# Neighbour sums by wide products: 101 chunks in eight groups, and unrolled SAGE rounds

## The chip, the core and the metric

The kernel runs on one core of one Trainium2 chip. The metric is the device time of one execution in microseconds. Before the change it is 2930.33 us in the median of three runs (2929.45 to 2930.36).

## What is computed

The reference takes 3125 nodes with 16 features and 103,125 directed edges, sorted by receiver. First an encode-process-decode graph network with 64-wide node and edge states: an edge and a node encoder, two message rounds, a decoder, a residual and a layer norm. Then two SAGE layers over the same edges, a residual and a layer norm. The change is about the SAGE part and its two sums over the neighbours:

```python
def _sage_conv(x, edge_index, W_l, b, W_r, num_nodes):
    src, dst = (edge_index[0], edge_index[1])
    msg_sum = segment_sum(x[src], dst, num_segments=num_nodes)
    deg = segment_sum(ones(...), dst, num_segments=num_nodes)
    agg = msg_sum / maximum(deg, 1.0)[:, None]
    return agg @ W_l + b + x @ W_r
h = relu(_sage_conv(x, edge_index, W1_l, b1, W1_r, n))   # 16 -> 32
out = _sage_conv(h, edge_index, W2_l, b2, W2_r, n)       # 32 -> 16
x = layernorm(x + out)
```

## The kernel before

The edges lie in 101 chunks (`NCH`) of 1024. As the receivers are sorted, a chunk's receivers fall into a window of 38 nodes (`WIN`) that begins at a base kept in `base_i`. The nodes lie in 7 blocks (`NB`) of 512.

The program runs through these stages: node phase 0, edge phase 0, node phase 1, edge phase 1, node phase 2 (with the decoder and the first layer norm), the first neighbour-sum pass (p = 2), the rounds of SAGE layer one, the second pass (p = 3), and the last rounds, which do SAGE layer two with the final layer norm. A flag computed from the data chooses between this path and a general one for edges that are not as local; the general one does not run here.

Edge phase 1 counts, for each chunk, how many edges lead from each of the 3125 senders to each of the 38 receivers of its window. These counts are a [128, 950] bf16 matrix: 25 blocks (`HI`) of 128 senders, each with 38 columns. They go to `pairs_dram`, laid out as (chunk, partition, 950), so that the load of one chunk is one block of 243.2 KB.

A pass then needs no gather. For each chunk TensorE (`weigh`) multiplies 25 times a 48-column weight (the node rows of 128 senders, split into three bf16 parts) with 38 columns of the counts, all 25 accumulated in one PSUM bank, the banks `ps_zt[0]` and `ps_zt[1]` in turn. SP loads the chunks into four buffers (`load_pairs`), three chunks ahead, each after the product that read its buffer before. VectorE (`add_sums`) loads the window's base into a register (`value_load`), waits for the product (`seg`) and its own last add (`added`), and adds 38 columns to `agg2` at the base; TensorE may be two chunks ahead. In the first pass VectorE also computes 1 / max(degree, 1) for 125 nodes after every fourth chunk (lines 1355 and 1358). The loops run four chunks a turn, with chunks 0 to 3 and 100 outside, so these have constant indices.

Before a pass, `split_rows` splits the node rows into three bf16 parts (five steps). It waits for all of them to be there (`x1`).

`sage_round` (layer one) and `last_round` (layer two) run in loops over the 7 blocks, one block of software pipelining. In a block of layer one VectorE copies x to `x_blk`, forms the mean `aggd` and clears `agg2`; TensorE does two fp32 products of 512 columns (lines 1026 and 1027), ScalarE the relu twice (to `h_blk` and `h_fm`), TensorE four small products (each appears as two MATMULs), and VectorE copies the result twice; SP stores the rows to a table, which only the general path reads. In a block of the last rounds TensorE does a bias product and eight small ones (lines 1051 and 1052), and VectorE the layer norm: seven steps, eleven of an inverse square root, one scaling; each step waits for the one before. SP stores each block of 512 rows.

SBUF buffers such as `edge_space`, `ohe_ring` or `sweep_oh` are dead once edge phase 1 is over; `pairs_in` and `row_parts` already lie in `edge_space`.

## Time and profile before

| | |
|---|---|
| time, median of 3 runs | 2930.33 us |
| span of the profiled execution | 2910.9 us |
| TensorE busy | 2332.9 us (80%) |
| VectorE busy | 1783.9 us (61%) |
| ScalarE busy | 641.4 us (22%) |
| GpSimd busy | 1633.3 us (56%) |
| mean granted TensorE clock | 0.858 |
| DMA, mean over the span | 85 GB/s |

The profile is that of one execution. Its span runs from the first to the last instruction; the time of a run has 19.4 us more than it. The edge phases take most of it, up to about 2430 us. A granted clock of 1.00 is 2.4 GHz for TensorE, and 0.50 is 1.2 GHz. PE is TensorE's matmuls, PEld its weight loads, DVE VectorE, ACT ScalarE; a q behind an engine's name marks its instruction queue, where register loads, register arithmetic, branches and semaphore waits are done.

### The profile page before, as it was taken

What the parts mean: (1) busy time and instruction counts of PE and PEld (TensorE: products, weight loads), DVE (VectorE), ACT (ScalarE), POOL (GpSimd) and SP (SyncE); (2) the same over time, 40 slices, a digit from 0 to 9 for tenths busy, and PEclk for the clock granted to TensorE, in tenths of its full rate; (3) what the DMA queues carried; (4) which work ended last, traced back from release to release, by engine and by line L of the source; (5) the groups of instructions that cost most, each with busy time, mean ns of one, the idle gap of its engine ahead of it and who ended that gap; (6) DMA issues with size and microseconds to landing.
All of it is one profiled execution on the core that took longest, in us unless ns stands there. A gap on an engine that the chain in (4) does not pass through costs nothing.

```text
span 2910.9 us, 64107 instructions
## 1 busy us (share of the span) xinstructions
PE 2332.9 (80%) x18493; PEld 1475.0 (51%) x18493; DVE 1783.9 (61%) x5758; ACT 641.4 (22%) x1051; POOL 1633.3 (56%) x1626
## 2 busy tenths in 40 slices
PE   1679989899989898775877788777877788877786
PEld 0446656565656565543444444444444443367485
DVE  3446666666666666456777777777877774433214
ACT  0123333333333333221222222212222222100100
POOL 1067777777777777307777777777777771000000
PEclk9999999999999999757999988889998886555565
DMA  1133333333333333113443343334433330066371
GB/s 43 38 71 80 79 80 79 80 79 80 80 82 80 83 79 80 47 39 94 96 98 96 94 96 97 93 94 97 98 93 94 92 94 18 3 169 170 83 223 39
DMA packets 264161, 248.29 MB, mean 85 GB/s; under 512 B 147998, under 2 KB 187040, under 8 KB 263956
## 3 DMA queue, kind: packets, MB, share of 16 engines
q1 hardware_dynamic: 212388, 194.52, 22.6%
q0 software_dynamic: 51712, 53.06, 11.8%
q8 instruction: 26, 0.43, 0.1%
q14 instruction: 35, 0.29, 0.0%
HBM read 189.04 MB, written 58.36 MB: 85 GB/s over the span
## 4 chain that ended last, share of the span: by engine, by line
PE 26%; POOL 24%; DMA 21%; issue 15%; DVE 6%; DVEq 3%; SPq 2%; ACT 2%; POOLq 0%; ACTq 0%
POOL edge_space L555 24%; DMA edge_space<-send_tab,idx_ring 12%; DMA idx_ring<-in_src_em 7%; PE ps_pre L901 3%; PE ps_seg L925 3%; PE ps_zt L843 2%; DVEq L1326 2%; PE ps_y L861 2%; PE ps_zt L992 2%; PE ps_pre L882 1%; DMA edge_space<-pairs_dram 1%; PE ps_y L764 1%; PE ps_pre L843 1%; PE ps_pre L889 1%; PE ps_misc L861 1%
## 5 line engine op out<-in xcount | busy, mean ns | idle before, releaser
L555 POOL DMA_INDIRECT edge_space<-send_tab,idx_ring x1616 | 1620.5, 1003 | 777.3 <-issue 480.1
L667 ACT ACTIVATE h_buf<-ps_pre,packed 128x512 f32<-128x512 f32 x303 | 208.2, 687 | 935.0 <-PE ps_pre L901 599.5
L1379 DVE TENSOR_REDUCE var_buf<-sq_buf 128x8 f32<-128x520 f32 x303 | 210.4, 694 | 305.5 <-ACT sq_buf L672 304.9
L882 PE MATMUL ps_pre<-ident,edge_space 128*128 128x128 f32 x808 | 141.1, 301 | 319.4 <-DMA edge_space<-send_tab,idx_ring 318.9
L925 PEld LDWEIGHTS ps_seg<-ohe_ring,edge_space 128*64 128x64 f32 x4848 | 298.9, 149 | 187.8 <-issue 180.9
L925 PE MATMUL ps_seg<-ohe_ring,edge_space 128*64 128x64 f32 x4848 | 342.5, 240 | 0.8 <-DVE agg L1407 0.8
L882 PEld LDWEIGHTS ps_pre<-ident,edge_space 128*128 128x128 f32 x808 | 93.5, 149 | 376.4 <-DMA edge_space<-send_tab,idx_ring 280.7
L901 PE MATMUL ps_pre<-e_ring,packed 128*128 128x512 f32 x404 | 263.2, 737 | 3.0 <-ACT e_ring L678 3.0
L861 PE MATMUL ps_y<-w_bd,h_buf 128*128 128x128 f32 x1624 | 246.1, 297 | 0.0
L992 PE MATMUL ps_zt<-edge_space 128*48 128x38 bf16 x5050 | 199.7, 200 | 42.0 <-DMA edge_space<-pairs_dram 15.5
L861 PEld LDWEIGHTS ps_y<-w_bd,h_buf 128*128 128x128 f32 x1624 | 206.2, 199 | 49.0 <-issue 49.0
L992 PEld LDWEIGHTS ps_zt<-edge_space 128*48 128x48 bf16 x5050 | 192.2, 123 | 49.9 <-issue 44.4
L1319 DVE TENSOR_SCALAR edge_space<-h_buf,now_key 128x950 bf16<-128x950 f16 x404 | 196.2, 493 | 10.2 <-PE ps_zt L843 6.3
L1407 DVE TENSOR_TENSOR agg<-agg,ps_seg 128x76 f32 (+1 forms) x404 | 84.6, 209 | 182.8 <-PE ps_seg L925 107.1
L1319 DVE TENSOR_SCALAR sweep_oh<-h_buf,now_key 128x950 bf16<-128x950 f16 x404 | 188.0, 469 | 0.0
L672 ACT ACTIVATE sq_buf<-ps_y 128x512 f32<-128x512 f32 x203 | 121.2, 597 | 264.7 <-PE ps_y L861 261.0
L1390 DVE SCALAR_TENSOR_TENSOR e_ring<-ps_zt,packed,e_ring 128x512 f32<-128x512 f32 x101 | 75.8, 750 | 116.7 <-PE ps_zt L869 115.4
L1330 DVE TENSOR_TENSOR agg<-agg,ps_zt 48x38 f32 x202 | 37.7, 187 | 165.1 <-PE ps_zt L992 120.0
L1384 DVE TENSOR_TENSOR edge_space<-ps_y,rstd_buf 128x512 f32<-128x512 f32 x203 | 135.5, 688 | 5.2
L1373 DVE TENSOR_TENSOR ohe_ring<-node_iota,rel_em 128x512 f32<-128x512 f32 x202 | 137.7, 682 | 0.0
L852 PE MATMUL ps_pre<-attr_ring,packed 16*128 16x512 f32 x202 | 122.7, 689 | 10.6 <-DMA attr_ring<-in_attr_fm 10.6
L1310 DVE TENSOR_TENSOR e_ring<-node_iota,dst_em 128x1024 bf16<-128x1024 f32 x101 | 122.9, 1217 | 0.0
(193 smaller groups left out, 3165.2 us busy)
## 6 DMA issues: line engine op xcount, KB each, us to landing
edge_space<-pairs_dram SPq DMA_DIRECT2D x202, 237.5 KB, 2.9
relb_ring<-rel_dram SPq DMA_DIRECT2D x202, 228.0 KB
edge_space<-send_tab,idx_ring POOLq DMA_INDIRECT x1616
e_dram<-e_ring SPq DMA_DIRECT2D x101, 256.0 KB
e_ring<-e_dram SPq DMA_DIRECT2D x101, 256.0 KB
pairs_dram<-edge_space SPq DMA_DIRECT2D x101, 237.5 KB
prw_ring<-recv_parts SPq DMA_DIRECT2D x404, 14.2 KB
attr_ring<-in_attr_fm SPq DMA_DIRECT2D x101, 32.0 KB
```

Source lines behind the costliest of these rows:

```text
L555: nc.gpsimd.indirect_dma_start(out=ring[u][:, t, :], out_offset=None, in_=tab, in_offset=bass.IndirectOffsetOnAxis(ap=idx_ring[u][:, t:t + ...
L667: nc.scalar.activation(h_buf[i], ps_pre[i][:, :], ACT.Silu, bias=bias).then_inc(h, 1)
L861: last = mm(y_bank(i, u)[:, j * P:(j + 1) * P], h_buf[i][:, j * P:(j + 1) * P], w1_bd[w][:, :], start=False, stop=j == J - 1)
L882: last = mm(ps_pre[1][:, j * P:(j + 1) * P], ring[u][:, 2 * j:2 * j + 2, :].rearrange("p t d -> p (t d)"), ident[:, :], is_transpose=ring ...
L901: mm(ps_pre[1][:, :], w_e[p][:, :], e[:, :], start=False, stop=True).then_inc(s["blk_pre"], 1)
L925: last = mm(ps_seg[at:at + rows, 2 * hf * WCOLS:(2 * hf + 1) * WCOLS], z, ohe_ring[u][:, t, :], start=j == 0, stop=j == J - 1)
L992: last = mm(ps_zt[u % 2][0:PROWS, 0:WIN], parts_flat[:, hi * PROWS:(hi + 1) * PROWS], pairs_in[u][:, hi * WIN:(hi + 1) * WIN], start=hi == ...
L1310: v.tensor_tensor(lo_oh[q], bc(node_iota[:, 0:P].unsqueeze(1), [P, TILES, P]), bc(lo_em[:, bass.ds(c * TILES, TILES)].unsqueeze(2), [P, TI ...
L1319: ins = v.tensor_scalar(pair_oh[g][:, i, :], pair_iota, now_key[q][:, t:t + 1], None, ALU.is_equal)
L1373: v.tensor_tensor(ohe_ring[u][:, :, :], bc(node_iota[:, 0:WCOLS].unsqueeze(1), [P, TILES, WCOLS]), bc(rel_em[:, bass.ds(c * TILES, TILES)] ...
L1379: v.tensor_reduce(out=var_buf[:, i, :], in_=sq_buf[i][:, :, :], axis=AX.X, op=ALU.add).then_inc(done, 1)
L1384: v.tensor_tensor(z[:, :, :], y_bank(i, u)[:, :].rearrange("p (t d) -> p t d", d=D), bc(rstd_buf[:, i, :].unsqueeze(2), [P, TILES, D]), AL ...
```

## The change

The counts of a pass are handled in 8 groups (`SPANS`) of 13 chunks, the last of 10.

- `pairs_dram` is laid out as (partition, chunk, 950), so a partition's row of one group is one run of 13 x 1900 bytes; the runs of neighbouring partitions begin 101 x 1900 bytes apart. Edge phase 1 stores a chunk as 128 pieces of 1900 bytes.
- The dead edge buffers are now parts of one allocation (`arena`), in which three whole groups fit (`pairs_in`). One DMA loads one group.
- The first three groups are loaded right after edge phase 1. Pass two begins with the last three groups of pass one, which are still there, and loads the other five (`ORDER`).
- A product is 25 matmuls for the whole group, 494 columns (13 windows of 38, 950 apart), into one bank. VectorE then adds the 13 windows one by one, with a register load each as before, and in pass one computes 1 / max(degree, 1) for 391 nodes after each group.
- The passes and the SAGE rounds are unrolled, so that indices, wait values and addresses other than the window's are constants.
- SAGE layer one reads x and h in place (no `x_blk`, no `h_blk`), has two `aggd` buffers and two PSUM banks, does one relu a block, and clears `agg2` in seven fills behind the rounds. The table is stored only on the general path.
- The last rounds put all 28 tiles in one bank: one bias product of 448 columns, 28 tiles' products with h, then 28 with the mean, one layer norm over [128, 28, 16], one store of 3584 rows.

The diff, cut to its core:

```diff
-SHARE = -(-N_NODES // (NCH // 4))
-LOADS = 4
+SPAN = 13
+SETS = 3
+SPANS = [range(c, min(c + SPAN, NCH)) for c in range(0, NCH, SPAN)]
+NT = NB * NBLK // P
+SHARE = -(-N_NODES // len(SPANS))
...
-        pairs_dram = dram("pairs_dram", (NCH, P, PAIRS), bf16)
+        pairs_dram = dram("pairs_dram", (P, NCH, PAIRS), bf16)
...
+        ORDER = [list(range(len(SPANS))), list(range(len(SPANS) - SETS, len(SPANS))) + list(range(len(SPANS) - SETS))]
...
             def load_pairs(p):
                 s = PH[p]
...
+                if p == 2:
+                    sp.wait_ge(edges_done[1], 1)
+                for n in range(SETS if p == 3 else 0, len(SPANS)):
+                    g, u, loads = set_in(p, n)
+                    wait(sp, s["seg"], n + 1 - SETS)
+                    cs = SPANS[g]
+                    sp.dma_start(pairs_in[u][:, 0:len(cs), :], pairs_dram[:, cs[0]:cs[-1] + 1, :]
+                                 ).then_inc(s[f"in{u}"], 16)
...
-            def weigh(s, c, u):
-                wait_all(pe, IDENT, (s["added"], c - 1), counts_in(s, c, u))
-                for hi in range(HI):
-                    last = mm(ps_zt[u % 2][0:PROWS, 0:WIN], parts_flat[:, hi * PROWS:(hi + 1) * PROWS],
-                              pairs_in[u][:, hi * WIN:(hi + 1) * WIN], start=hi == 0, stop=hi == HI - 1)
-                last.then_inc(s["seg"], 1)
+            def weigh(p):
+                s = PH[p]
+                pe.wait_ge(s["table"], 5)
+                for n in range(len(SPANS)):
+                    g, u, loads = set_in(p, n)
+                    cs = SPANS[g]
+                    wait(pe, s["added"], sum(len(SPANS[ORDER[p - 2][m]]) for m in range(n - 1)))
+                    wait(pe, s[f"in{u}"], 16 * loads)
+                    for hi in range(HI):
+                        last = mm(ps_zt[n % 2][0:PROWS, 0:len(cs) * WIN].rearrange("p (c w) -> p c w", w=WIN),
+                                  parts_flat[:, hi * PROWS:(hi + 1) * PROWS],
+                                  pairs_in[u][:, 0:len(cs), hi * WIN:(hi + 1) * WIN], start=hi == 0, stop=hi == HI - 1)
+                    last.then_inc(s["seg"], 1)
...
+            def sage_first(b):
...
+                wait(pe, nd["h"], b - 1)
+                pe.wait_ge(nd["aggd"], b + 1)
+                mm(y, s_w1r[:, :], x1_fm[:, cols], start=True, stop=False)
+                mm(y, s_w1l[:, :], aggd[b % 2][:, :], start=False, stop=True).then_inc(nd["pre"], 1)
...
+            for b in range(NB + 1):
+                if b < NB:
+                    sage_first(b)
+                if b:
+                    sage_second(b - 1)
...
+            nd = ND[4]
+            mm(ps_y[0][:, 0:NT * D_NODE], ones[0:1, :], bc(s_b2.unsqueeze(1), [1, NB, J * D_NODE]),
+               start=True, stop=False)
+            for t in range(NT):
+                mm(ps_y[0][:, t * D_NODE:(t + 1) * D_NODE], h_fm[:, t * P:(t + 1) * P], s_w2r[:, :],
+                   start=False, stop=False)
+            for b in range(NB):
+                pe.wait_ge(nd["aggd"], b + 1)
+                for j in range(J):
+                    t = b * J + j
+                    last = mm(ps_y[0][:, t * D_NODE:(t + 1) * D_NODE], aggd[b % 2][:, j * P:(j + 1) * P], eyes,
+                              start=False, stop=t == NT - 1)
+                last.then_inc(nd["parts"], 1)
...
+            def add_sums(p):
+                s = PH[p]
+                done = 0
+                for n in range(len(SPANS)):
+                    g, _, _ = set_in(p, n)
+                    for i, c in enumerate(SPANS[g]):
+                        at = dve.value_load(base_i[0:1, 2 * c:2 * c + 1], min_val=0, max_val=N_NODES - 1)
+                        dve.wait_ge(s["seg"], n + 1)
+                        wait(dve, s["added"], done)
+                        tgt = agg2[0:PROWS, bass.ds(at, WIN)]
+                        v.tensor_tensor(tgt, tgt, ps_zt[n % 2][0:PROWS, i * WIN:(i + 1) * WIN],
+                                        ALU.add).then_inc(s["added"], 1)
+                        done += 1
+                    if p == 2:
+                        cols = slice(n * SHARE, (n + 1) * SHARE)
+                        v.tensor_scalar(rdeg[:, cols], agg[0:PROWS, 1, cols], 1.0, None,
+                                        ALU.max).then_inc(s["inverted"], 1)
+                        dve.wait_ge(s["inverted"], n + 1)
+                        v.reciprocal(rdeg[:, cols], rdeg[:, cols])
...
+            nd = ND[3]
+            dve.wait_ge(st["consts"], 1)
+            for b in range(NB + 1):
+                if b < NB:
+                    wait(dve, nd["pre"], b - 1)
+                    mean_in(nd, b)
+                if b:
+                    dve.wait_ge(nd["tab"], b)
+                    v.tensor_copy(t2_em[:, b - 1, :], ps_y[(b - 1) % 2][:, 0:J * D_NODE]).then_inc(nd["x1"], 1)
+            dve.wait_ge(nd["aggd"], NB)
+            for b in range(NB):
+                v.tensor_copy(agg2[0:PROWS, b * NBLK:(b + 1) * NBLK], bc(zero[:, :], [PROWS, NBLK])
+                              ).then_inc(nd["zeroed"], 1)
...
+            step(v.tensor_tensor(last_x, ps_y[0][:, 0:NT * D_NODE].rearrange("p (t d) -> p t d", d=D_NODE),
+                                 x1_em[:, :, :].rearrange("p b (j d) -> p (b j) d", d=D_NODE), ALU.add))
```

`set_in(p, n)` gives the n-th group of a pass, its buffer, and how many loads have gone to that buffer by then; `mean_in(nd, b)` multiplies `agg2` by `rdeg` for one block.

## Rows read from the trace of the kernel before

**Rows 1.** Busy time by stage: stretch, its us, busy us (instructions) per engine, PEclk, DMA share, GB/s.

```profile
2561.50:2685.20 123.70, 101.39 (x2525) 98.19 (x2525) 47.47 (x151) 0.00 (x0) 0.00 (x0) 0.58 0.70 193
2685.20:2736.20 51.00, 38.77 (x84) 14.91 (x84) 12.54 (x36) 8.73 (x14) 0.00 (x0) 0.50 0.04 4
...
2740.30:2851.90 111.60, 98.34 (x2525) 94.02 (x2525) 18.84 (x101) 0.00 (x0) 0.00 (x0) 0.65 0.76 217
2851.90:2910.90 59.00, 34.47 (x126) 31.16 (x126) 30.25 (x148) 0.00 (x0) 0.00 (x0) 0.50 0.04 4
```

**Rows 2.** Chain of waits, one add of pass one: start us, us, what.

```profile
2567.78 0.09 DVE agg L1330
...
2567.90 0.31 DVEq L1326
...
2568.25 0.19 DVEq L1326
...
2568.53 0.04 DVEq L1327
...
2568.62 0.02 DVEq L315
...
2568.78 0.09 DVE agg L1330
```

**Rows 3.** Timeline of pass two: start us, us, engine, operation, idle before, releaser.

```profile
2809.10 0.19 DVE L1330 TENSOR_TENSOR agg<-agg,ps_zt 48x38 f32 x1 [1.09 <-PE ps_zt L992]
```

**Rows 4.** Timeline of edge phase 1, wide bf16 products.

```profile
2396.43 1.78 PE L843 MATMUL ps_zt<-edge_space,e_ring 128*128 128x494 bf16 x8
...
2398.05 1.78 PE L843 MATMUL ps_zt<-sweep_oh,e_ring 128*128 128x494 bf16 x8
```

**Rows 5.** VectorE's queue, chunk 1 of pass one: duration ns, first to last start us.

```profile
L315 DVEq EVENT_SEMAPHORE  x1: 21/21/21, 2563.5 to 2563.5; - x1
```

**Rows 6.** Timeline of VectorE, the end of pass one.

```profile
2683.41 0.19 DVE L1330 TENSOR_TENSOR agg<-agg,ps_zt 48x38 f32 x1 [0.80 <-DVE agg L1330]
2683.71 0.22 DVE L1355 TENSOR_SCALAR n_fm<-agg  x1
2684.03 0.93 DVE L1358 RECIPROCAL n_fm<-n_fm  x1
```

**Rows 7.** Stretch of 1 us at the first loads, columns as in rows 1.

```profile
2560.00:2561.00 1.00, 0.00 (x0) 0.00 (x0) 0.95 (x2) 0.00 (x0) 0.00 (x0) 0.50 1.06 338
```

**Rows 8.** Timeline of SAGE layer one, one block.

```profile
2698.73 1.88 PE L1026 MATMUL ps_pre<-x_blk,packed 16*32 16x512 f32 x2 [1.38 <-issue]
...
2702.38 1.88 PE L1033 MATMUL ps_y<-packed,h_blk 32*128 32x16 f32 x8
...
2702.94 0.67 DVE L1515 TENSOR_TENSOR aggd<-agg,n_fm 48x512 f32 x1
2703.71 0.42 DVE L1517 COPY agg<-node_iota 48x512 f32 x1
```

**Rows 9.** Timeline at the start of pass two.

```profile
2737.78 0.63 DVE L1346 TENSOR_TENSOR edge_space<-edge_space 128x448 f32<-128x448 f32 x1
2738.44 0.39 DVE L1347 CAST edge_space<-edge_space 128x448 bf16<-128x448 f32 x1
...
2740.30 1.16 PE L992 MATMUL ps_zt<-edge_space 128*48 128x38 bf16 x25 [4.78 <-DMA edge_space<-pairs_dram]
```

**Rows 10.** Timeline of the last block.

```profile
2901.16 0.61 PE L1051 MATMUL ps_y<-packed,aggd 48*128 48x16 f32 x2
...
2901.69 0.60 PE L1052 MATMUL ps_y<-packed,h_blk 32*128 32x16 f32 x2
...
2904.47 0.22 DVE L1232 TENSOR_TENSOR xs<-ps_y,x_em 128x64 f32<-128x64 f32 x1 [1.04 <-PE ps_y L1052]
...
2908.33 0.22 DVE L1243 TENSOR_TENSOR outn<-xc,rstdn 128x64 f32<-128x64 f32 x1
```

**Rows 11.** Stretch of the last store, columns as in rows 1.

```profile
2909.60:2910.00 0.40, 0.00 (x0) 0.00 (x0) 0.00 (x0) 0.00 (x0) 0.00 (x0) 0.50 0.77 78
```

More of the change, by code:

```diff
@@ L125, in build, with part @@
         ones_bf = sb("ones_bf", [P, P], bf16)
-        node_iota = sb("node_iota", [P, NPAD])
+        set_words = SPAN * PAIRS // 2
+        arena = sb("arena", [P, SETS * set_words])
+        arena_at = [0]
+        def part(words, shape=None, dt=f32, rows=P):
+            at = arena_at[0]
+            arena_at[0] = at + words
+            assert arena_at[0] <= SETS * set_words
+            view = arena[0:rows, at:at + words]
+            return view if dt == f32 else view.bitcast(dt)
+        node_iota = part(NPAD)
         flag = sb("flag", [1, 1], i32)
         base_i = sb("base_i", [1, NCH * 2], i32)
-        dst_em = sb("dst_em", [P, NCH * TILES])
-        rel_em = sb("rel_em", [P, NCH * TILES])
+        dst_em = part(NCH * TILES)
+        rel_em = part(NCH * TILES)
         n_fm = sb("n_fm", [D, NPAD])
@@ L358, in chunk, with set_of, set_in @@
             return c + d, k + (u % 2 + d) // 2, (u + d) % 4
-        def counts_in(s, c, u):
-            return s[f"in{u}"], 4 * (c - u) + 16
+        ORDER = [list(range(len(SPANS))), list(range(len(SPANS) - SETS, len(SPANS))) + list(range(len(SPANS) - SETS))]
+        def set_of(i):
+            return (i + len(SPANS) - SETS) % SETS
+        def set_in(p, n):
+            g = ORDER[p - 2][n]
+            u = g % SETS if p == 2 else set_of(n)
+            loads = sum(1 for m in range(n + 1)
+                        if (ORDER[p - 2][m] % SETS if p == 2 else set_of(m)) == u and not (p == 3 and m < SETS))
+            return g, u, loads
         BANKS = [(0, HI0 * WIN), (HI0 * WIN, PAIRS)]
@@ L718, in _ @@
             either(2)
-            def relu_round(b, q):
+            for b in range(NB):
                 nd = ND[3]
-                if near(b, 0) is not None:
-                    wait(act, nd["tab"], value(act, b))
-                    act.wait_ge(nd["pre"], b + 1)
-                    for dst in (h_blk[:, :], h_fm[:, bass.ds(b * NBLK, NBLK)]):
-                        last = nc.scalar.activation(dst, ps_pre[0][0:D_SAGE, :], ACT.Relu, bias=s_b1[:, :])
-                    last.then_inc(nd["h"], 1)
-            block_rounds(act, 1, relu_round)
+                act.wait_ge(nd["pre"], b + 1)
+                nc.scalar.activation(h_fm[:, b * NBLK:(b + 1) * NBLK], ps_pre[b % 2][0:D_SAGE, :], ACT.Relu,
+                                     bias=s_b1[:, :]).then_inc(nd["h"], 1)
             either(3)
@@ L1040, in _ @@
             pe.wait_ge(edges_done[3], 1)
[L1042 to L1055 removed]
+            nd = ND[4]
[6 more added lines that the diff above has]
+                pe.wait_ge(nd["aggd"], b + 1)
+                for j in range(J):
+                    t = b * J + j
+                    last = mm(ps_y[0][:, t * D_NODE:(t + 1) * D_NODE], aggd[b % 2][:, j * P:(j + 1) * P], eyes,
+                              start=False, stop=t == NT - 1)
+                last.then_inc(nd["parts"], 1)
         @block.vector
@@ L1061, in _ @@
             chain = [0]
-            zero = node_iota[0:PROWS, 0:1]
+            zero = sb("zero", [PROWS, 1])
+            v.memset(zero[:, :], 0.0)
             def link(ins):
@@ L1275, in body @@
                     if decoded:
-                        wait(dve, nd["stored"], 16 * last)
                         wait(dve, nd["x1t"], last)
@@ new lines, in _, with step @@
+            dve.wait_ge(nd["aggd"], NB)
+            for b in range(NB):
+                v.tensor_copy(agg2[0:PROWS, b * NBLK:(b + 1) * NBLK], bc(zero[:, :], [PROWS, NBLK])
+                              ).then_inc(nd["zeroed"], 1)
+            dve.wait_ge(nd["zeroed"], NB)
+            either(3)
+            nd = ND[4]
+            for b in range(NB):
+                wait(dve, nd["parts"], b - 1)
+                mean_in(nd, b)
+            dve.wait_ge(nd["parts"], NB)
+            n = [0]
+            def step(ins):
+                n[0] += 1
+                ins.then_inc(nd["own"], 1)
+                dve.wait_ge(nd["own"], n[0])
@@ new lines, in _ @@
+            step(v.tensor_tensor(last_x, ps_y[0][:, 0:NT * D_NODE].rearrange("p (t d) -> p t d", d=D_NODE),
+                                 x1_em[:, :, :].rearrange("p b (j d) -> p (b j) d", d=D_NODE), ALU.add))
+            step(v.tensor_reduce(out=last_m, in_=last_x, axis=AX.X, op=ALU.add))
+            step(v.tensor_scalar(last_m, last_m, 1.0 / D_NODE, None, ALU.mult))
+            step(v.tensor_tensor(last_c, last_x, bc(last_m.unsqueeze(2), [P, NT, D_NODE]), ALU.subtract))
+            step(v.tensor_tensor(last_q, last_c, last_c, ALU.mult))
@@ L1557 @@
+            step(v.tensor_reduce(out=last_v, in_=last_q, axis=AX.X, op=ALU.add))
+            step(v.tensor_scalar(last_v, last_v, 1.0 / D_NODE, EPS, ALU.mult, ALU.add))
+            inverse_sqrt(last_r, last_v, nd["newton2"], 0, (), last_t, last_i.bitcast(i32))
+            v.tensor_tensor(outn, last_c, bc(last_r.unsqueeze(2), [P, NT, D_NODE]), ALU.mult).then_inc(nd["x1"], 1)
 IN = {
```

184 lines of the change are left out of this document (54 added, 130 removed).

## The prediction

> **What bounds the kernel now.** I first cut the span into stages with the busy time of each engine. The change leaves the two edge phases and the node phases alone but for addresses, so four stretches matter [rows 1]: the first neighbour-sum pass (123.7 us), the first SAGE stage (51.0), the second pass (111.6) and the last stage (59.0). In both passes TensorE is busy for 80 to 90% and the DMA engines for 0.70 and 0.76, so either could be taken for the bound. The chain of waits tells otherwise. Between two adds in the middle of pass one it holds nothing but VectorE's own queue [rows 2]: 0.12 us after an add starts, the register load of the window's base runs (0.31), then 0.19 of register work, an ALU_OP of line 1327, a semaphore event, an address, and the next add begins exactly 1.00 us after the last. The add itself takes 0.19. Pass two goes at the same pace, and every fourth add comes 0.28 us later, at the loop's branch (1.09 idle where the others have 0.81) [rows 3]. So 100 steps of about (3 x 1.00 + 1.28) / 4 = 1.07 make 107 of the 111.6 us; in pass one each round of four has a reciprocal besides. **The adds' queue on VectorE bounds both passes**; the products and the loads are close behind it and mostly hidden.
>
> **The products.** A group's 13 chunks now go through 25 matmuls of 494 columns instead of 325 of 38. In the edge phase eight wide bf16 matmuls (mean 475 columns) start 1.62 us before the next eight at full clock [rows 4], 0.21 us for 494 columns, so a group costs 25 x 0.21 = 5.2 us at 2.4 GHz and 10.4 at 1.2 GHz, against 13 us now at 40 ns a matmul at the lower level. This leaves the path only if the products were on it, which they are not. What it adds is a lead-in: the first add waited for 25 short matmuls (1.2 us), now for the whole first group, P = 5.2 to 10.4 us. TensorE comes out of stages at 0.50 granted clock [rows 1] and the passes averaged 0.58 and 0.65, between the levels; no row shows a wide product there, both ends are equally near, and I take the middle, **P = 7.8**. Later products need P within 13 adds and are hidden.
>
> **The adds.** Their number stays 202, each with its register load. Unrolling makes the index and both wait values constants. A chunk of the peeled, static part of the loop already shows what is then left: its queue has the load, the register work and, 0.6 us after the add of 2562.9, the semaphore event [rows 5], with no ALU_OP of line 1327 before it. That is 0.09 us less (from 2568.53 to 2568.62 in [rows 2]), so the pitch becomes 1.00 - 0.09 = **0.91 us**, with no loop branch. The bound from above is 1.00 (nothing gained but the branch).
> The Trainium skill (DMA: Bandwidth & Descriptors, Latency and other measured facts) gives about 600 ns as the floor of a register load from memory and says the compiler unrolls four times to spread it. The row has 0.31, and the measurement decides; with 0.6 the pitch would be 1.20 and the two passes would each be some 29 us longer than in my sum.
>
> **Pass two.** P + 0.1 + 100 x 0.91 + 0.2 = 7.8 + 91.3 = 99.1 us instead of 111.6: **-12.5** (ends -15 with P = 5.2, -1 with P = 10.4 and a pitch of 1.00).
>
> **Pass one.** The reciprocal goes from 25 pieces of 125 columns to 8 of 391. In the last round [rows 6] the maximum starts 0.30 after its add, takes 0.22, the reciprocal follows 0.10 later and takes 0.93; the next add's load runs meanwhile, so I put it 0.07 behind. Per column that is 7.4 ns, so 391 take 2.91, and the maximum 0.22 + 266 / 0.96 ns = 0.50 (an estimate by one column a cycle, as the 0.63 us for 448 and 0.22 for 64 columns of [rows 9, 10] suggest). From that add to the next: 0.30 + 0.50 + 0.10 + 2.91 + 0.07 = 3.88. The pass: 7.8 + 0.1 + 93 x 0.91 + 7 x 3.88 + 3.8 behind the last add = 123.5 against 123.7: **0** (ends -3 and +11). The reciprocals keep their sum and the lead-in eats what the pitch gives.
>
> **Loads.** A group is 13 x 243.2 KB = 3.16 MB. At the start of pass one, with four loads queued and TensorE idle, the engines moved 338 GB/s [rows 7], 9.4 us a group; the passes averaged 193 and 217 [rows 1], which was what the adds asked for, and 14.6 us at 217. Three groups are loaded before node phase two, whose DMA was idle, and three are kept. The load for the fourth group of pass two goes out at P and is wanted two groups of adds (23.7 us) later; each next one is wanted 11.8 us on. At 9.4 us a load none is late, at 14.6 the last lands about 4 us late. I take nothing, with +4 as the end.
>
> **Start of pass two.** The first product waited 1.4 us for a load after the last cast (2738.44 + 0.39 to 2740.30) [rows 9]; its group is now resident: **-1.4**. At pass one there was no such wait.
>
> **SAGE stage.** TensorE's work stays: 3.65 us for the two wide fp32 products of a block and 1.9 for the eight small ones [rows 8], 7 x 5.5 = 38.7. Gone are the copies of x and h, and the relu's hold on the bank. But the new VectorE order puts the mean of block b behind the copy of block b-2's result, and TensorE's next product stands behind that mean: copy 0.22 for 64 columns [rows 10], mean 0.67 [rows 8] and two semaphores, 1.1 us in five blocks, 5.5. The seven zero fills (0.42 each, 0.35 overlapped) were hidden in the round and now stand ahead of the split: 2.7. With 1.2 in front and 0.4 behind: 48.5 against 51.0, **-2.5** (ends -8, if the fills and stalls hide, and +1).
>
> **Last stage.** Blocks followed each other at 8.3 us, of which TensorE used 5 and the rest was VectorE's chain of small steps. Now: 448 bias columns (1.65, from 1.9 for 512), 28 + 28 pairs of matmuls at 0.53 [rows 10] = 29.9, then one chain. It took 4.1 us for one block (2904.47 to 2908.33 + 0.22) [rows 10]; six of its 19 steps grow from 0.22 to 0.63 [rows 9], so 6.5. In front 0.3, behind it the store: as before some 2.2, plus 196 KB more at the 78 GB/s of a store [rows 11], 2.5. Sum 0.3 + 1.65 + 29.9 + 6.5 + 2.2 + 2.5 = 43.0 against 59.0: **-16.0** (ends -30, should the denser stream get the full clock, which this 16-column work did not have (0.50, [rows 1]), and -11 if the 64-byte pieces cost double).
>
> **Sum.** -12.5 + 0 - 1.4 - 2.5 - 16.0 = -32.4. The profiled span was 2910.9; with it 2878.5. The median is 19.4 us above the span, which I keep: 2930.3 - 32.4 = **2898 us**.
>
> **Rivals.**
> - *The adds' pitch does not fall* (straight-line code must be brought in once instead of looping, or the register work after the load paces it): 1.00 instead of 0.91 on 200 steps is +18, so 2916. Against it are the static chunks [rows 5], but there are only five per pass. Chance 0.13. From a pitch of 1.07 the change gains nothing.
> - *The adds speed up much more*, because constant loads run ahead of the adds; then TensorE at the lower clock bounds, 80 us a pass and one group's adds: 88 and 94 instead of 99 and 123.5, 2857 us. Against it: in the static chunks the load still starts behind the add. Chance 0.08.
> - *Slower: the group loads bound.* They read 24.7 KB runs 191.9 KB apart, where each load had been one block. With L us a group the passes are about 28.5 + 4.8 L and 29.2 + 5 L. They leave the shadow near 225 GB/s, and the whole change breaks even at L = 20.2 us, 157 GB/s; at 140 the sum is +24, 2954 us. For it: no row shows such runs. Against it: 338 GB/s with 1.9 KB runs. Chance 0.06.
> The Trainium skill (DMA: Bandwidth & Descriptors, the table row on HBM row pitch) measured copies at 207 GB/s with rows 512 KiB apart and 103 with 4 MiB apart. At 207 the formula gives 57.7 + 9.8 x 15.3 = 208, against 222.6 for the passes of my sum: still hidden but for the late end; no run here shows such a pitch yet.
>
> **From cases to numbers.** Forecast 0.70, rivals 0.13, 0.08 and 0.06, and 0.03 for something else. The range takes the P and pitch ends, the late load and the first rival, and the better part of the last stage's ends: 2882 to 2918. 0.2% (5.9 us) is about what a measurement of this kernel can tell from no change. Faster 0.90, same 0.04, slower 0.06.
>
> **What would show it.** Right: adds 0.91 apart within a group in both passes, whatever the clock; one wait of VectorE for a product per pass, P long; no add waiting for a load; eight reciprocals of 2.9 us; a last stage near 43. Wrong: adds at 1.00 or more (first rival) or under 0.8 (second); products that wait for loads (third); a stage of the SAGE layers at more than 51 or 59 us.

## The result and the profile after

The changed kernel took **2867.26 us** (median of 4 runs, 2861.98 to 2869.23) where the kernel before took 2930.35 (4 runs, 2929.45 to 2936.53): a ratio of 0.9778 with a 95% interval of 0.9764 to 0.9792, 2.2% or 63 us faster. The forecast was 2898 with a range of 2882 to 2918. The direction was right, and VectorE's queue of adds does set the passes of the changed kernel, as forecast; but the gain is twice the size, and the time lies below the range.

The stages after, in the columns of [rows 1]. The second stretch is the SAGE stage, then pass two and the last stage (the split of 2.6 us between 2731.60 and 2734.20 is left out, as before):

```profile
core 0: us, PE busy (x) PEld busy (x) DVE busy (x) ACT busy (x) POOL busy (x), PEclk, DMA share, GB/s
2577.30:2684.10 106.80, 58.51 (x200) 24.86 (x200) 40.81 (x118) 0.00 (x0) 0.00 (x0) 0.72 0.35 142
2684.10:2731.60 47.50, 38.59 (x84) 14.82 (x84) 8.04 (x22) 4.75 (x7) 0.00 (x0) 0.50 0.00 1
2734.20:2826.30 92.10, 53.50 (x200) 23.27 (x200) 18.84 (x101) 0.00 (x0) 0.00 (x0) 0.78 0.43 172
2826.30:2863.70 37.40, 25.67 (x114) 24.70 (x114) 10.87 (x27) 0.00 (x0) 0.00 (x0) 0.50 0.06 7
```

Beside [rows 1] and the forecasts:

| stretch | before | forecast | after |
|---|---|---|---|
| pass one | 123.7 | 123.5 | 106.8 |
| SAGE stage | 51.0 | 48.5 | 47.5 |
| wait for a load at the start of pass two | 1.4 | 0 | 0 |
| pass two | 111.6 | 99.1 | 92.1 |
| last stage | 59.0 | 43.0 | 37.4 |

From the end of the first split to the end of the span it was 349.4 us (2910.9 - 2561.5) and is 286.4 (2863.7 - 2577.3): 63.0 less, the whole difference of the medians. TensorE is now busy for 55% of pass one (58.51 of 106.80) and 58% of pass two, and the DMA engines for 0.35 and 0.43: neither is near a bound.

In the chain of waits, the same step as [rows 2], an add of pass one and what follows it until the next (the gaps of 0.03 to 0.05 us between instructions are left out):

```profile
2590.68 0.19 DVE agg L1365
2590.87 0.14 DVEq L1361
...
2591.05 0.19 DVEq L1361
...
2591.27 0.02 DVEq L1361
...
2591.34 0.02 DVEq L330
...
2591.41 0.05 DVEq L1365
...
2591.51 0.18 DVE agg L1365
```

The next add comes after 0.83 us, not 0.91. The ALU_OP ahead of the semaphore event is gone, as forecast. What was not forecast stands in the second row: the chain shows only the last 0.14 us of the register load. The load takes 0.30 to 0.31, so it began 0.02 to 0.03 us behind the start of the add, where in [rows 2] it began 0.12 behind.

VectorE around a reciprocal of pass one, to be read beside [rows 6]:

```profile
2595.64 0.19 DVE L1365 TENSOR_TENSOR agg<-agg,ps_zt 48x38 f32 x1 [0.66 <-DVE agg L1365]
2595.75 0.35 DVE L1370 TENSOR_SCALAR n_fm<-agg 48x391 f32<-48x391 f32 x1
2596.14 2.59 DVE L1373 RECIPROCAL n_fm<-n_fm 48x391 f32<-48x391 f32 x1
2598.65 0.12 DVE L1365 TENSOR_TENSOR agg<-agg,ps_zt 48x38 f32 x1
2598.98 0.19 DVE L1365 TENSOR_TENSOR agg<-agg,ps_zt 48x38 f32 x1 [0.20 <-DVE agg L1365]
```

From the add to the next it is 3.01 us, forecast 3.88; and the add behind that one follows after only 0.33. The loads of both adds ran beside the reciprocal; line 1361 between the add of 2595.64 and 2599:

```profile
L1361 DVEq TENSOR_LOAD <-base_i x2: 304/306/309, 2596.2 to 2597.0; - x2
```

What VectorE and TensorE waited for (engine and line, for whom; us in total, times, longest), VectorE in pass one, then TensorE in both passes and the stage between:

```profile
DVE agg L1365 <- DVE agg L1365: 52.8, 86, 1.0
DVE agg L1365 <- PE ps_zt L1014: 12.9, 8, 8.1
...
PE ps_zt L1014 <- DVE agg L1365: 53.6, 12, 5.6
PE ps_pre L1050 <- DVE aggd L1542: 24.2, 6, 19.2
```

One wait of 8.1 us for a product is the lead-in P; the seven others put down to a product, 4.8 us together, are about as long as the gaps between other adds. From then on TensorE waits for VectorE, 53.6 us in twelve stops, and nobody for a load. Five group loads of 3087.5 KB are left in pass two, and they land a median of 10.1 us after their issue; from 2770 to 2780 us the DMA engines moved 345 GB/s.

### The profile page after: what moved, and what is told of

Its sections match the earlier page's. It is cut to its first block, busy times and chain, and to the rows that moved or that the text cites. A ratio compares the mean times of both kernels' runs of the same rounds, so it can differ in the third digit from the quotient of the medians.

```text
span 2863.7 us, 52486 instructions
## 1 busy us (share of the span) xinstructions
PE 2247.6 (78%) x13831; PEld 1331.9 (47%) x13831; DVE 1760.1 (61%) x5590; ACT 638.0 (22%) x1044; POOL 1651.3 (58%) x1626
## 4 chain that ended last, share of the span: by engine, by line
POOL 26%; PE 25%; DMA 20%; issue 16%; DVE 7%; DVEq 3%; SPq 2%; ACT 1%; POOLq 0%; ACTq 0%
POOL arena L576 26%; DMA arena<-send_tab,idx_ring 11%; DMA idx_ring<-in_src_em 7%; PE ps_pre L918 3%; PE ps_seg L942 3%; PE ps_zt L860 2%; DVEq L1361 2%; PE ps_zt L1014 2%; PE ps_y L878 2%; PE ps_pre L899 1%; PE ps_y L781 1%; PE ps_pre L860 1%; DVE agg L1365 1%; PE ps_y L860 1%; PE ps_misc L878 1%
## 5 line engine op out<-in xcount | busy, mean ns | idle before, releaser
L576 POOL DMA_INDIRECT arena<-send_tab,idx_ring x1616 | 1638.5, 1014 | 771.9 <-issue 484.3
L899 PE MATMUL ps_pre<-ident,arena 128*128 128x128 f32 x808 | 143.5, 305 | 323.9 <-DMA arena<-send_tab,idx_ring 323.6
L1349 DVE TENSOR_SCALAR arena<-h_buf,now_key 128x950 bf16<-128x950 f16 x808 | 390.1, 490 | 11.1 <-PE ps_y L860 5.6
L942 PEld LDWEIGHTS ps_seg<-arena 128*64 128x64 f32 x4848 | 300.6, 150 | 191.4 <-issue 184.4
L942 PE MATMUL ps_seg<-arena 128*64 128x64 f32 x4848 | 344.2, 240 | 0.7 <-DVE agg L1439 0.7
L918 PE MATMUL ps_pre<-arena,packed 128*128 128x512 f32 x404 | 267.9, 749 | 3.0 <-ACT arena L699 3.0
L860 PE MATMUL ps_zt<-arena 128*128 128x494 bf16 (+1 forms) x800 | 174.6, 371 | 0.0
L1014 PE MATMUL ps_zt<-arena,agg_blk 128*48 128x494 bf16 (+1 forms) x400 | 112.0, 451 | 62.9 <-DVE agg L1365 53.6
L860 PE MATMUL ps_pre<-arena 128*128 128x494 bf16 x408 | 155.7, 382 | 0.0
L860 PE MATMUL ps_y<-arena 128*128 128x456 bf16 x408 | 148.2, 363 | 0.0
L1405 DVE TENSOR_TENSOR arena<-arena 128x512 f32<-128x512 f32 x202 | 138.4, 685 | 0.0
## 6 DMA issues: line engine op xcount, KB each, us to landing
arena<-pairs_dram SPq DMA_DIRECT2D x12, 3087.5 KB, 11.0
```

The costliest lines, as they stand in the source:

```text
L576: nc.gpsimd.indirect_dma_start(out=ring[u][:, t, :], out_offset=None, in_=tab, in_offset=bass.IndirectOffsetOnAxis(ap=idx_ring[u][:, t:t + ...
L860: last = mm(pair_bank(q, bk)[:, 0:hi - lo], lo_oh[q][:, t, :], pair_oh[g][:, i, lo:hi], start=t == 0, stop=t == TILES - 1)
L899: last = mm(ps_pre[1][:, j * P:(j + 1) * P], ring[u][:, 2 * j:2 * j + 2, :].rearrange("p t d -> p (t d)"), ident[:, :], is_transpose=ring ...
L918: mm(ps_pre[1][:, :], w_e[p][:, :], e[:, :], start=False, stop=True).then_inc(s["blk_pre"], 1)
L942: last = mm(ps_seg[at:at + rows, 2 * hf * WCOLS:(2 * hf + 1) * WCOLS], z, ohe_ring[u][:, t, :], start=j == 0, stop=j == J - 1)
L1014: last = mm(ps_zt[n % 2][0:PROWS, 0:len(cs) * WIN].rearrange("p (c w) -> p c w", w=WIN), parts_flat[:, hi * PROWS:(hi + 1) * PROWS], pairs ...
```

## The experiments

Each run stands beside the kernel before on the same chip, whose median was 2918.74 us (7 runs) for experiments 1, 2, 6 and the first run of 9, 2929.86 (13) for 3, 4, 5 and 7, and 2918.97 (7) for 8, the second run of 9, and 10. The edge and node phases ahead of the passes ended between 2561 and 2581 us in the profiled executions, whichever kernel ran, so stages tell more than whole times. They are cut as above; "pass one" is from the end of the split to the end of the last reciprocal.

**1. The kernel before, again.** No edit.

> The kernel before, unchanged, profiled on the same chip as the experiments. The profile shown before had a span of 2910.9 us for a median of 2930.3, the changed kernel's 2863.7 for a run of 2865.5, and its first pass begins 15.8 us later. Theory: the four stages behind the edge phases keep 123.7, 51.0, 111.6 and 59.0 us, and only the stages in front of them differ from execution to execution; the span is then about 2 us under the time. Rival: the changed kernel's edge phases are slower by themselves, and here pass one begins near 2561 us again.

2919.66 us (one run); 123.7, 51.0, 112.1 and 57.9 us for pass one, the SAGE stage, pass two and the last stage. The stages repeat to about 1 us. Pass one began at 2570.4, so the later start in the changed kernel's profile (2577.3 beside 2561.5) is not shown to be its own. Its span was 2917.7, 2 us under its own time. So the 19.4 us that the prediction found between a span and the median were for the most part the spread of the front phases between two executions.

**2. The adds in a loop of one turn a group**, so that the load's address would come from a register.

```diff
+                    with dve.Fori(g, g + 1) as k:
                     for i, c in enumerate(SPANS[g]):
-                        at = dve.value_load(base_i[0:1, 2 * c:2 * c + 1], ...)
+                        at = dve.value_load(base_i[0:1, bass.ds(2 * (SPAN * k + i), 1)], ...)
```

> The changed kernel, but each group's adds stand in a loop of one turn, so that the address of every base load is computed from the loop's register; waits and products as they are. Theory: the 0.09 us that the forecast's pitch of 0.91 had too much is this arithmetic: adds go from 0.82 to about 0.91 apart, 186 x 0.09 = 17 us in both passes, with 16 loop entries some 20 us in all against the changed kernel. Rival: the pitch fell because straight-line code runs ahead of the adds in another way: then adds stay at 0.82 and only the loop entries cost, 5 us.

2855.84 us (2852.16 to 2856.92), ratio 0.9775, interval 0.9755 to 0.9795; pass one 107.2, pass two 93.6: the adds stayed 0.82 to 0.83 apart, and the entries of the loops cost 1.5 us in pass two. But the trace shows that the edit did not do what it was for. Line 1362 around three adds (operation, times; duration min/median/max, first to last start):

```profile
L1362 DVEq TENSOR_LOAD <-base_i x3: 297/308/314, 2601.3 to 2602.9; - x3
L1362 DVEq FUSED_REGOPS  x3: 190/190/190, 2601.6 to 2603.3; - x3
```

There is one register instruction of 190 ns a chunk, the one behind the load, and none ahead of it: a loop of one turn leaves no index arithmetic. So the theory was not tested, and the run does not speak for its rival either. The same view of the kernel before (run 1, three adds as well) shows what it should have put back:

```profile
L1326 DVEq FUSED_REGOPS  x5: 57/57/190, 2601.3 to 2603.3; - x5
...
L1326 DVEq TENSOR_LOAD <-base_i x3: 297/306/311, 2601.4 to 2603.4; - x3
```

Five register instructions for three loads, three of them of 57 ns, the first at 2601.3 where the add starts. That led to the next two runs.

**3. Register arithmetic ahead of the load**, in straight-line code. `general` is the flag that chose the branch; it is zero when the kernel runs, but the compiler can't know it.

```diff
-                        at = dve.value_load(base_i[0:1, 2 * c:2 * c + 1], ...)
+                        at = dve.value_load(base_i[0:1, bass.ds(general + 2 * c, 1)], ...)
```

> The changed kernel, straight-line adds, but the address of each base that is loaded is a sum with a register that holds zero at run time (the flag that chose the branch), so that one register instruction has to stand ahead of every load; waits stay constants. Theory: in the loop of the kernel before, a 57 ns register instruction of line 1326 ran between the add and the load (load 0.12 us after the add's start instead of 0.02 to 0.03), and that is the 0.09 us by which my pitch of 0.91 was too long. Then the pitch goes from 0.82-0.83 back to 0.91 to 0.92: pass one 106.9 + 93 x 0.09 = 115.3, pass two 92.1 + 100 x 0.09 = 101, the whole 17 us slower than the changed kernel. Rival (the earlier load comes from straight-line code itself, not from its address): pitch and passes as in the changed kernel, 107 and 92.

2887.25 us (2879.98 to 2896.44), ratio 0.9867, interval 0.9838 to 0.9896; pass one 115.5, pass two 101.4, both within 0.4 us of what was expected. Of the 100 gaps between adds in pass two 94 were 0.91 to 0.93 us. The chain, one add and its successor's load:

```profile
2790.70 0.09 DVE agg L1365
2790.79 0.03 issue
2790.82 0.30 DVEq L1361
```

The load begins 0.12 us after the add again, as in [rows 2]. **The theory held**: one register instruction of some 60 ns ahead of the load costs 0.09 us a chunk.

**4. A register value in the wait for the products.**

```diff
-                        dve.wait_ge(s["seg"], n + 1)
+                        dve.wait_ge(s["seg"], dve.to_reg(general + n + 1))
```

> The changed kernel, but the value of each add's wait on the products is a sum with the same register (one ALU instruction, as line 1327 had in the loop); the load's address is constant. Theory (the step of my prediction that took 0.09 us from this instruction): pitch 0.91 to 0.92, 17 us slower than the changed kernel, and the load again 0.02 to 0.03 us behind the add's start. Rival (the ALU instruction hides beside the add, and the whole gain of the pitch comes from elsewhere): pitch 0.82 to 0.83. If both this and the kernel with register addresses show 0.91, the two instructions together are the 0.18 us between 1.00 and 0.82.

2864.82 us (2862.84 to 2866.29), ratio 0.9781, interval 0.9759 to 0.9803; pass one 106.4, pass two 92.8. By the totals the rival is right; the trace says why that decides nothing by itself. The value is the same for a whole group, and around five adds there is one ALU_OP only:

```profile
L1362 DVEq ALU_OP  x1: 40/40/40, 2791.6 to 2791.6; - x1
```

Where it stands, the gap is 0.90 us, and 0.82 on both sides of it:

```profile
2790.15 0.19 DVE L1365 TENSOR_TENSOR agg<-agg,ps_zt 48x38 f32 x1 [0.63 <-DVE agg L1365]
2790.97 0.18 DVE L1365 TENSOR_TENSOR agg<-agg,ps_zt 48x38 f32 x1 [0.64 <-DVE agg L1365]
2791.87 0.19 DVE L1365 TENSOR_TENSOR agg<-agg,ps_zt 48x38 f32 x1 [0.71 <-DVE agg L1365]
2792.69 0.19 DVE L1365 TENSOR_TENSOR agg<-agg,ps_zt 48x38 f32 x1 [0.63 <-DVE agg L1365]
```

Pass two has six such gaps of 0.90. So an ALU_OP for the wait costs 0.08 to 0.09 us in each chunk that has one, which is what the prediction took for it. With run 3, 0.82 + 0.09 + 0.09 = 1.00 us, the pitch of the kernel before; no run put both instructions back in every chunk, so this sum is not measured as one.

**5. The kernel before, with only its adds and reciprocals in a straight line.**

```diff
-                        rounds(dve, 0, 0, lambda c, k, u: sage_body(p, c, k, u), LOADS)
+                        for c in range(NCH):
+                            sage_body(p, c, c // 2, c % 4)
```

> The kernel before with only VectorE's adds and reciprocals written out in a straight line; products stay 25 short matmuls a chunk in their loop, loads one chunk each. Theory: the adds' own queue would allow 0.82, but short products cost 25 x 40 ns = 1.0 us a chunk at the lower clock (about half that at the full one), so TensorE takes over as the bound: pass two 95 to 104 us instead of 112, pass one 113 to 120 instead of 123.7, together 12 to 25 us less than before; the SAGE and last stages as before (51 and 58). Rival (unrolling is all the gain of the passes, wide products none): passes of 84 to 86 and 104 to 108, even shorter than in the changed kernel by the lead-in of 7 to 8 us each, together 43 to 48 us less.

2916.54 us (10 runs, 2909.41 to 2925.03), ratio 0.9964, interval 0.9944 to 0.9985; pass one 109.0, pass two 112.9, 14.7 less and 0.8 more than in run 1. The waits of pass two, VectorE and then TensorE:

```profile
DVE agg L1330 <- PE ps_zt L992: 94.0, 101, 2.7
...
PE ps_zt L992 <- DMA edge_space<-pairs_dram: 13.4, 17, 4.5
PE ps_zt L992 <- DVE agg L1330: 1.3, 3, 0.5
```

Every add now waits for products, and the products for VectorE almost never. At a granted clock of 0.50 a hundred short matmuls take 4.32 us, 1.08 a chunk of 25. Over pass two, at 0.64, TensorE is busy for 99.37 us, and with the 13.4 that chunk loads kept it waiting that makes 112.8 of the 112.9. The theory held in kind (TensorE takes over as the bound), but both stages fell outside what it gave. In pass two the chunk loads came on top, which it had not counted; pass one took 109.0 and not 113 to 120, at a granted clock of 0.70 where the kernel before had 0.58. The straight line without the wide products is worth 0.4%, and the two belong together: adds 0.82 apart throughout are only seen where a group's products leave TensorE idle.

**6. The last stage in turns, on the same tile**: one product of h, one of the mean, and so on, instead of 28 and then 28. The same 56 products, in another order.

```diff
+            def of_h(t):
                 mm(ps_y[0][:, t * D_NODE:(t + 1) * D_NODE], h_fm[:, t * P:(t + 1) * P], s_w2r[:, :], ...)
...
                     t = b * J + j
+                    of_h((t + 0) % NT)
                     last = mm(ps_y[0][...], aggd[b % 2][:, j * P:(j + 1) * P], eyes, ...)
```

> The changed kernel, but in the last stage each tile's product with h stands right before its product with the mean, as in the kernel before, instead of 28 of one kind and then 28 of the other. Theory: the turn from one kind to the other is what made a product cost 0.53 us instead of 0.425: 56 x 0.107 = +6 us, last stage 43 instead of 37.4. Rival: products are quicker because the stream has no gaps: then the stage stays within 1 us.

2859.44 us (2851.57 to 2862.03), ratio 0.9783, interval 0.9759 to 0.9807; last stage 43.1 instead of 37.4. The timeline shows each fp32 product as a pair of matmuls (x2). The 28 products of h and the 28 of the mean in the changed kernel, and then three products in turns:

```profile
2828.28 11.96 PE L1076 MATMUL ps_y<-packed,h_fm 32*128 32x16 f32 x56
2840.17 12.12 PE L1082 MATMUL ps_y<-packed,aggd 48*128 48x16 f32 x56
```

```profile
2835.94 0.60 PE L1076 MATMUL ps_y<-packed,h_fm 32*128 32x16 f32 x2
2836.47 0.60 PE L1084 MATMUL ps_y<-packed,aggd 48*128 48x16 f32 x2
2837.01 0.60 PE L1076 MATMUL ps_y<-packed,h_fm 32*128 32x16 f32 x2
```

In turns a pair starts 0.53 us after the last, as in [rows 10]; in a row of one kind 28 pairs take 11.96 or 12.12, 0.43 each. Over 56 products the 0.10 make 5.6 of the 5.7 us. That leaves open whether it is the change of kind or the second write to the same 16 columns.

**7. In turns, on different columns**: as run 6 with `of_h((t + 14) % NT)`.

> The last stage with the 28 products of h and the 28 of the mean alternating one by one, as in the run with turns on the same tile (43.1 us instead of 37.4), but a pair works on different columns of the bank (14 tiles apart). Theory (the alternation of the two kinds costs the 0.1 us a product, by the reload of a weight of another shape): 43 us again. Rival (it is the second write to the same 16 columns right behind the first): back at 37 to 38.

2868.39 us (one run); last stage 43.1, pairs 0.53 apart:

```profile
2836.45 0.61 PE L1084 MATMUL ps_y<-packed,aggd 48*128 48x16 f32 x2
2836.99 0.60 PE L1076 MATMUL ps_y<-packed,h_fm 32*128 32x16 f32 x2
```

It is the alternation between 32-row and 48-row products, and not the columns. Which part of it (the row count, or something else in which the two kinds differ) wasn't tried.

**8. Nothing kept for pass two**: eight loads instead of five, all after the end of pass one.

```diff
-                        if (ORDER[p - 2][m] % SETS if p == 2 else set_of(m)) == u and not (p == 3 and m < SETS))
+                        if (ORDER[p - 2][m] % SETS if p == 2 else set_of(m)) == u)
...
                 if p == 2:
                     sp.wait_ge(edges_done[1], 1)
-                for n in range(SETS if p == 3 else 0, len(SPANS)):
+                else:
+                    sp.wait_ge(edges_done[2], 1)
+                for n in range(len(SPANS)):
```

> The changed kernel with nothing kept for pass two: all eight groups are loaded again once pass one has ended, in order, the first three of them during the SAGE stage. Theory: a group's load lands 10 to 18 us after its issue and the SAGE stage gives it 47 us, and no add or product of the changed kernel ever waited for a load, so the three kept groups save nothing: 0 to within 2 us of the changed kernel, pass two 92, SAGE 47.5. Rival (keeping is worth what three loads take, or the loads disturb the SAGE stage's work): 10 us or more longer, up to 3 x 10.

2854.79 us (2845.99 to 2858.51), ratio 0.9772, interval 0.974 to 0.9803, where the changed kernel has 0.9778 on its own chip; pass one 105.8, SAGE stage 47.5, pass two 91.6, last stage 37.3. The DMA moved 176 GB/s in the SAGE stage instead of 1, and nothing became slower. The three kept groups save no time here; the loads hide without them.

**9. One register load for the 13 bases of a group**, and one wait for its products.

```diff
+            regs = [dve.alloc_register(f"base{i}") for i in range(SPAN)]
...
-                    for i, c in enumerate(SPANS[g]):
-                        at = dve.value_load(base_i[0:1, 2 * c:2 * c + 1], ...)
-                        dve.wait_ge(s["seg"], n + 1)
+                    cs = SPANS[g]
+                    dve.load(regs[0:len(cs)], base_i[0:1, 2 * cs[0]:2 * cs[-1] + 1:2])
+                    for i, c in enumerate(cs):
+                        at = dve.snap(regs[i], min_val=0, max_val=N_NODES - 1)
+                        if i == 0:
+                            dve.wait_ge(s["seg"], n + 1)
```

> The changed kernel, but the 13 window bases of a group are fetched into 13 registers by one load ahead of its adds. Theory: the load and the register work behind it (0.34 + 0.22 of the 0.82 us) pace the passes; with them gone adds are 0.3 to 0.4 apart, 4 to 5 us a group, and the products (5.5 to 8 us a group) or the loads (about 9 us a group) bound: pass two 65 to 75 us instead of 92, pass one 70 to 85 instead of 107, 40 to 60 us off the whole. Rival: the wait of each add for the one before is what paces them: adds stay above 0.6 apart and both passes lose less than 25 us together.

2786.56 us (2778.53 to 2788.77), ratio 0.9545, interval 0.9525 to 0.9564; pass one 65.8, pass two 59.9, the others as in the changed kernel. Both passes are shorter than the theory gave (70 to 85 and 65 to 75). It was run once more beside run 10:

> The kernel with one register load for a group's 13 bases, as measured before (0.9545 of the kernel before), here beside the next one on the same chip: 2785 to 2800 us, passes 65.8 and 59.9, SAGE 47.1.

2781.37 us (2779.71 to 2783.49), ratio 0.9529, interval 0.9503 to 0.9554; pass one 66.9, pass two 60.4. The stages came within 1.1 us of what was expected, the time 4 us under it. The adds of pass two and the load, two rows of VectorE's timeline and one of the view of the load's line:

```profile
2703.50 3.04 DVE L1370 TENSOR_TENSOR agg<-agg,ps_zt 48x38 f32 x10 [2.39 <-issue]
2709.63 0.51 DVE L1370 TENSOR_TENSOR agg<-agg,ps_zt 48x38 f32 x2 [3.08 <-issue]
```

```profile
L1363 DVEq TENSOR_LOAD <-base_i x7: 2275/2935/2962, 2693.9 to 2735.3; - x7
```

Ten adds take 3.04 us, 0.32 from one to the next. The load of 13 registers takes 2.94, 0.23 a register. 13 x 0.32 + 2.9 = 7.1 us a group against 13 x 0.825 = 10.7. So the single loads, with the 0.19 of register work and the wait for the product behind each, were what held the adds at 0.82; the edit takes out all three, and no run parts them. The theory's next bound did not come: in the second run TensorE waits 10.4 us for adds and 5.7 for loads over both passes, and apart from the two lead-ins VectorE waits for no product, but 24.6 us in its own queue. This version beats both kernels.

**10. The same, with the mean of block b+1 ahead of the copy of block b-1, and the zero fills inside the round.**

```diff
+            mean_in(nd, 0)
             for b in range(NB + 1):
-                if b < NB:
-                    wait(dve, nd["pre"], b - 1)
-                    mean_in(nd, b)
+                if b + 1 < NB:
+                    wait(dve, nd["pre"], b)
+                    mean_in(nd, b + 1)
                 if b:
                     ...
+                if b < NB:
+                    dve.wait_ge(nd["aggd"], b + 1)
+                    v.tensor_copy(agg2[0:PROWS, b * NBLK:(b + 1) * NBLK], ...).then_inc(nd["zeroed"], 1)
```

> The same kernel, and in the first SAGE stage the mean of block b+1 is made ahead of the copy of block b-1's result, and each block's sums are zeroed within the round instead of all seven behind the last. Theory (step of my prediction on this stage): the stall of 1.00 us of TensorE in front of five or six blocks goes, 5 to 6 us, and the fills, 2.4 us, hide: SAGE stage 39 to 40 instead of 47.1, the whole 7 to 8 us less than the run beside it. Rival (the fills and copies now stand between a product and its mean, so that TensorE waits for them instead): 45 us or more, the whole less than 3 us better.

2775.05 us (2773.88 to 2782.2), ratio 0.9505, interval 0.9481 to 0.953. The stage in both kernels (run 9 again, then this one):

```profile
2632.37:2679.50 47.13, 38.59 (x84) 14.82 (x84) 8.00 (x21) 4.75 (x7) 0.00 (x0) 0.50 0.00 1
```

```profile
2640.13:2679.51 39.38, 38.38 (x84) 14.82 (x84) 8.10 (x23) 4.75 (x7) 0.00 (x0) 0.50 0.00 0
```

TensorE is busy for 38.38 of 39.38 us, and its waits for a mean have gone from 18.0 us in six (the 13.0 ahead of the first included) to that one 13.0. **The theory held**: 7.7 us less in the stage. In the medians it is 6.3 us, and the two intervals of the ratio still overlap, because the front phases spread by more than that.

## Why the prediction was wrong

It said -32.4 us and the profile has -63.0. Step by step:

- *VectorE's adds bound both passes*: right for the changed kernel, where TensorE waits for them 53.6 us in twelve stops, and for pass one of the kernel before. For its pass two it was wrong. The prediction read the chain at one place of pass one and took pass two to be the same, as the common gap is 1.00 us there too. The chain of the whole of that pass two (2738.8 to 2851.9) lies mostly on products and chunk loads:

```profile
by line: PE ps_zt L992 39.6%; DMA edge_space<-pairs_dram 32.1%; DVEq L1326 12.4%; issue 10.5%; DVE agg L1330 2.3%; DVEq L1330 1.2%; DVEq L1327 1.0%; DVEq L340 0.9%; SPq L495 0.7%; DVEq L315 0.5%
```

In run 5 a quicker queue alone gained that pass nothing (112.9 beside 112.1). VectorE's queue, the products and the chunk loads kept nearly the same pace there, and the wide products and group loads were needed as much as the unrolling. The sum for pass two was built up anew from P and the pitch, so this is not what put the number off.

- *The lead-in P = 7.8*: the size came out, 8.0 us (2577.34 to 2585.37) and 8.1 (2734.24 to 2742.34), but with luck. It was the middle between two levels of the clock, taken for want of a row; in the trace the clock rises within the first group. In pass two, where the products run without a gap from 2734.24 on:

```profile
2734.20:2739.20 5.00, 4.96 (x13) 1.97 (x14) 0.00 (x0) 0.00 (x0) 0.00 (x0) 0.50 0.00 0
2740.30:2742.30 2.00, 2.00 (x11) 0.95 (x10) 0.00 (x0) 0.00 (x0) 0.00 (x0) 1.00 0.00 0
```

- *The adds' pitch of 0.91*: **the step that failed first**, a mis-sized term. The prediction took one instruction of the loop away, the ALU_OP of the wait (0.09 each, run 4), and overlooked a second, the register instruction of 57 ns that computes the load's address between add and load (0.09 each, run 3). The pitch is 0.82 to 0.83. In pass two, 8.1 + 96 x 0.823 + 4 x 1.19 + 0.2 = 92.1 against 99.1 foreseen: the whole 7.0. The four gaps of 1.17 to 1.21 (pass one has four too) are not explained by any run; in that of 2755.53 the load starts 0.40 us after the add instead of 0.02.
- *The bound from above of 1.00 with no end below 0.91*: the range was built on the belief that only less could be gained. The second rival was such an outcome, and the low end of 2882 left it out.
- *Pass one, 0*: wrong by 16.7. The working there is now 8.1 + 82 x 0.825 + 4 x 1.18 + 7 x 0.33 + 7 x 3.01 + 3.1 = 106.9. Against 93 gaps of 0.91 that is 9.9 less for the adds, of which 7 x (0.82 - 0.33) = 3.4 is the load beside the reciprocal that the forecast did not count. The reciprocal's step of 3.01 instead of 3.88 gives 7 x 0.87 = 6.1 and the tail 0.7. In the step of 3.88 three pieces were too long: the maximum starts 0.11 behind its add and not 0.30, it takes 0.35 and not 0.50, and the reciprocal 2.59 and not 2.91.
- *The SAGE stage, 48.5*: near, 47.5. The forecast's stall is there in five blocks: the mean starts at 2694.22 behind the copy of 2694.08, and TensorE's next product comes at 2695.04 after 1.00 us idle. The fills stand ahead of the split, 2.42 us in all. Run 10 takes both away.
- *The last stage, 43.0*: wrong by 5.6, all of it the price of a pair of products, 0.53 from a stretch where the two kinds took turns and 0.43 where they do not (runs 6 and 7). The other terms came as forecast: from the start of the bias product to the next 1.66 (1.65), the chain of small steps 2852.33 to 2859.11, 6.8 (6.5).
- *No load late, -1.4 at the start of pass two*: right. Run 8 adds that the margin was so wide that keeping three groups wasn't needed.
- *The rivals*: the slower ones did not come. The second named a time of 2857, nearest of all, but not by what happened: it had the loads run ahead of the adds within a group and TensorE as the bound at the lower clock. Within a group the loads still start behind their add (only beside a reciprocal do they run ahead), the pitch is 0.82 and not under 0.8, and TensorE is busy for at most 58%. The third, slow group loads, is answered by the 345 GB/s at its row pitch of 191.9 KB. Its working had a slip: it added the two passes before comparing. With its L = 15.3 pass two alone would have been 29.2 + 5 x 15.3 = 105.7 us, over its 99.1, and not hidden.

The Trainium skill (DMA: Bandwidth & Descriptors, Latency and other measured facts) was cited with a floor of 600 ns for a register load; the trace after disagrees as that of before did, with 0.31 us for one; in run 9 a load of 13 took 2.94.

**What the trace of before would have told.** The prediction used the static chunks of the peeled loop for the missing ALU_OP and read nothing else there. Their queue holds the rest too. Line 1326 around the add of 2562.87:

```profile
L1326 DVEq TENSOR_LOAD <-base_i x1: 299/299/299, 2562.9 to 2562.9; - x1
L1326 DVEq FUSED_REGOPS  x1: 190/190/190, 2563.2 to 2563.2; - x1
```

One register instruction and not two, and the load starts with the add. The adds there are still 1.00 apart, with the product named as what each waited for (`0.81 <-PE ps_zt L992` in the rows below); in run 5, where the whole pass is straight-line, 76 of the adds of pass one wait so. The pitch alone hid it. And in the same static round the maximum stands 0.12 us behind its add:

```profile
2565.87 0.19 DVE L1330 TENSOR_TENSOR agg<-agg,ps_zt 48x38 f32 x1 [0.81 <-PE ps_zt L992]
2565.99 0.21 DVE L1355 TENSOR_SCALAR n_fm<-agg 48x125 f32<-48x125 f32 x1
```

The prediction took its 0.30 from the last round [rows 6].

## What to carry to other kernels

When a loop is unrolled, list every queue instruction of one turn of the looped code and one of a peeled turn side by side, and take the difference of the whole lists: here two instructions of 40 and 57 ns each cost 0.09 us, and only one was counted. Where single register loads pace an engine, load all registers of a group at once; here that gave another 2.3% of the time before, about as much again as the whole change. Read the chain of waits in each stage and over the whole of it: a common gap of 1.00 us stood in both passes, and what ended it differed. Take the price of an operation from a stretch where it stands in the same company as after the change: the same small products cost 0.53 us in turns and 0.43 in a row.

## What was not expected of the hardware

- A register load of 13 words takes 2.94 us (0.23 each) and a single one 0.31, but each single one brings 0.19 us of register work and the gaps between instructions. Without them, and without a wait for the product in each chunk, the adds fall from 0.82 to 0.32 us apart.
- Alternating fp32 products of 32 and 48 rows cost 0.10 us more a pair than the same products sorted by kind, on the same columns or on others.
- A reciprocal of 48x391 took 2.59 us (6.6 ns a column) and one of 48x125 0.93 (7.4 ns).
- The granted clock of the passes rose from 0.58 and 0.65 to 0.72 and 0.78 though TensorE's busy time fell from 101.39 and 98.34 us to 58.51 and 53.50. With one register load a group (run 9) it was 0.88 and 0.92. In all of these the last stage stayed at 0.50, with 16-column products.
